# Ten column products of the last chunk moved from VectorE to ScalarE and GpSimd, with seven more row sums on GpSimd

## The diff under test

Of the column steps from 104 to 184 of the last chunk every fifth, ten in all, is shared: ScalarE copies `u` to the `prod` buffer, which frees `u`, and GpSimd multiplies the `prod` buffer in place, in two halves. Sums over such a product are issued six steps after it instead of four. In the stretch from the first to the last of these steps every third row sum left to ScalarE goes to GpSimd, seven in all. ScalarE's row sums are held back where a shared step comes within two steps. The counts of `prod_ready`, which VectorE raises, leave out the shared steps (`multiplied`).

```diff
+SHARED_FROM, SHARED_TO, SHARED_EVERY = 104, 184, 5
+SHARED_LAG = 2
...
+SHARED = [(CHUNKS - 1) * N + n for n in COLUMNS[CHUNKS - 1] if SHARED_FROM <= n < SHARED_TO][SHARED_EVERY - 1::SHARED_EVERY]
+def multiplied(x):
+    return x + 1 - sum(y <= x for y in SHARED)
+def shared_before(x):
+    return sum(y <= x for y in SHARED)
...
     on_pool = set(others[POOL_EVERY - 1::POOL_EVERY])
+    late = [x for x in others if SHARED[0] - POOL_EVERY <= x <= SHARED[-1] and x not in on_pool]
+    on_pool.update(late[1::3])
...
+def sum_at(c, j):
+    last = COLUMNS[c][last_product(c, j)]
+    late = any(c * N + COLUMNS[c][x] in SHARED for x in range(last_product(c, j - 1) + 1 if j else 0, last_product(c, j) + 1))
+    return last + LAG + (SHARED_LAG if late else 0)
...
-            while sums and sums[0][0] * N + COLUMNS[sums[0][0]][last_product(*sums[0])] + LAG <= c * N + n:
+            while sums and sums[0][0] * N + sum_at(*sums[0]) <= c * N + n:
                 add_sum()
...
-            while j < len(order) and steps < HOLD and order[j][0] not in ("transpose", "top", "turn", "copy z"):
+            while j < len(order) and steps < HOLD and order[j][0] not in ("transpose", "top", "turn", "copy z") and not shared(order[j]):
...
-        if o[0] in ("transpose", "top", "copy z") and (i + 1 == len(order) or order[i + 1][0] != "top"):
+        if (o[0] in ("transpose", "top", "copy z") or shared(o)) and (i + 1 == len(order) or order[i + 1][0] != "top"):
...
+    for x in SHARED:
+        place = max(i for i, o in enumerate(out) if o[0] + (o[3] if o[1] == "reduce" else 0) / 2 <= x + 1.5) + 1
+        out.insert(place, (x + 1, "multiply", x))
...
+            def multiply_shared(x):
+                c, n = divmod(x, N)
+                step, m = STEPS[c][n], COLUMNS[c].index(n)
+                pool.wait_ge(u_copied, SHARED.index(x) + 1)
+                pool.wait_ge(emb_ready, turned(c, step, part_of(c, n)) + 1)
+                t = emb_at(c, banks_of(step)[0])
+                for h in (0, 1):
+                    product = prod[:, (c * N_COLUMNS + m) % PRING, h, :]
+                    last = nc.gpsimd.tensor_tensor(product, product, emb[:, t + h if step[0] == "half" else t, :], ALU.mult)
+                last.then_inc(shared_ready, 1)
...
+            def copy_shared(c, n, o):
+                m = COLUMNS[c].index(n)
+                act.wait_ge(u_ready, c * N + n + 1)
+                act.wait_ge(sums_done, PRODUCT_SUMMED[c * N_COLUMNS + m - PRING])
+                nc.scalar.activation(prod[:, (c * N_COLUMNS + m) % PRING, :, :], u[:, BUFFER[o], :, :], ACT.Copy
+                                     ).then_inc(u_copied, 1)
...
-                if o[0] == "pairs":
+                if o[0] == "pairs" and not shared(o):
                     multiply(o[1], o[2], o)
...
-                if last[0] == "pairs":
-                    pe.wait_ge(prod_ready, last[1] * N + last[2] + 1)
+                if shared(last):
+                    pe.wait_ge(u_copied, shared_before(last[1] * N + last[2]))
+                elif last[0] == "pairs":
+                    pe.wait_ge(prod_ready, multiplied(last[1] * N + last[2]))
...
-                pe.wait_ge(prod_ready, c * N + COLUMNS[c][last_product(c, j)] + 1)
+                at = c * N + COLUMNS[c][last_product(c, j)]
+                pe.wait_ge(prod_ready, multiplied(at))
+                if shared_before(at):
+                    pe.wait_ge(shared_ready, shared_before(at))
```

More of the change, by code:

```diff
@@ L612, in make_order, with shared @@
     return out
+def shared(o):
+    return o[0] == "pairs" and o[1] * N + o[2] in SHARED
 def make_room(order):
@@ L738, in pair_tower @@
         prod_ready = sem("prod_ready")
+        u_copied = sem("u_copied")
+        shared_ready = sem("shared_ready")
         sums_done = sem("sums_done")
@@ L820, in reduce_row @@
                 if i == 0:
-                    pool.wait_ge(prod_ready, at + 1)
+                    pool.wait_ge(prod_ready, multiplied(at))
                     if c >= 2 and at == min(x for x in ON_POOL if x >= c * N):
@@ L839, in _ @@
                     gather(*o[1:])
+                elif o[0] == "multiply":
+                    multiply_shared(o[1])
                 else:
@@ L868, in copy_emb @@
                 if emb_before(c, i) is not None:
-                    act.wait_ge(prod_ready, emb_before(c, i) + 1)
+                    act.wait_ge(prod_ready, multiplied(emb_before(c, i)))
                 at = samples(c, q)
@@ L914, in reduce_rows @@
             def reduce_rows(c, n):
-                act.wait_ge(prod_ready, c * N + n + 1)
+                act.wait_ge(prod_ready, multiplied(c * N + n))
                 r = ON_SCALAR.index(c * N + n)
@@ L955, in copy_top @@
                     act.dma_start(y[c, :, :], ysb[0:P:TILE, :]).then_inc(out_stored, 16)
+            def copy_shared(c, n, o):
[4 more added lines that the diff above has]
+                                     ).then_inc(u_copied, 1)
             for o in ORDER:
-                if o[0] == "transpose":
+                if shared(o):
+                    copy_shared(o[1], o[2], o)
+                elif o[0] == "transpose":
                     copy_emb(o[1], o[2], o[3], o)
@@ L1068, in reduce_row @@
             def reduce_row(c, n):
-                dve.wait_ge(prod_ready, c * N + n + 1)
+                dve.wait_ge(prod_ready, multiplied(c * N + n))
                 if c >= 2 and c * N + n == min(x for x in ON_VECTOR if x >= c * N):
```

## What the kernel has to compute

```python
e = jnp.stack([tbl_f[ids[:, f]] for f in range(40)], axis=1)   # (2048, 40, 64)
i_idx, j_idx = np.triu_indices(40, k=1)
viW = jnp.einsum('bpd,pde->bpe', e[:, i_idx, :], W)            # W: (780, 64, 64)
z = jnp.einsum('bpe,bpe->bp', viW, e[:, j_idx, :])
h = jnp.concatenate([z, dense_ctx], axis=1)                    # (2048, 796)
h = jnp.maximum(h @ W_top1 + b_top1, 0.0)                      # 512
h = jnp.maximum(h @ W_top2 + b_top2, 0.0)                      # 256
y = h @ W_top3                                                 # (2048, 1)
```

## The kernel as it stood

| | |
|---|---|
| time, median of 3 runs | 1139.94 us (1136.76 to 1141.43) |
| profiled execution, its own time | 1142.98 us |
| its span in the profile | 1140.3 us |
| TensorE (PE) busy | 1114.8 us, 98% |
| VectorE (DVE) busy | 958.9 us, 84% |
| ScalarE (ACT) busy | 861.1 us, 76% |
| GpSimd (POOL) busy | 740.7 us, 65% |
| granted TensorE clock, mean | 0.993 |

### One profiled run, no edit

The page is one execution under the profiler, slowest core; times in us unless marked ns, Lnnn a source line. Parts: engine busy times, 40 slices in busy tenths (PEclk is TensorE's granted clock), DMA queues, the critical chain, the costliest instruction groups (busy, mean ns, idle before and its releaser), DMA issues.

```text
span 1140.3 us, 52519 instructions
## 1 busy us (share of the span) xinstructions
PE 1114.8 (98%) x21300; PEld 515.5 (45%) x21300; DVE 958.9 (84%) x841; ACT 861.1 (76%) x6611; POOL 740.7 (65%) x891
## 2 busy tenths in 40 slices
PE   8799999999999999999999999999999999999999
PEld 4357766565643333333465333333355333333333
DVE  5889899999759689999977868999985878999970
ACT  2966668999949479999876655698983756699971
POOL 7766677777757447888887645788885656422310
PEclk9889999999999999999999999999999999999999
DMA  6445444555322333233222322233232233222000
GB/s 185 132 138 130 120 124 132 132 132 139 77 69 75 87 96 77 71 88 78 80 69 63 83 81 84 73 87 79 71 80 57 74 83 95 57 60 66 21 2 18
DMA packets 60956, 98.79 MB, mean 87 GB/s; under 512 B 17061, under 2 KB 17077, under 8 KB 60714
## 3 DMA queue, kind: packets, MB, share of 16 engines
q1 hardware_dynamic: 35876, 65.08, 19.0%
q0 software_dynamic: 20224, 20.75, 9.6%
q10 hardware_dynamic: 4614, 9.61, 2.6%
HBM read 95.37 MB, written 0.01 MB: 84 GB/s over the span
## 4 chain that ended last, share of the span: by engine, by line
PE 85%; ACT 7%; POOL 2%; issue 2%; DVE 2%; DMA 1%; DVEq 0%
PE u L1182 34%; PE u L1168 20%; PE zacc L1196 17%; PE u L1238 7%; ACT row_prod L926 7%; PE u L1111 3%; PE u L1255 2%; POOL gathered L812 2%; DVE prod L1066 1%; DMA gathered<-tbl,index 1%; PE u L1226 1%; POOL first_fields L812 1%; DVE row_prod L1035 0%; PE u L1214 0%; ACT emb L880 0%
## 5 line engine op out<-in xcount | busy, mean ns | idle before, releaser
L926 ACT ACTIVATE row_prod<-row_prod 128x64 f32<-128x64 f32 x3248 | 776.5, 243 | 54.1 <-DVE row_prod L1035 53.5
L1066 DVE TENSOR_TENSOR prod<-u,emb 128x1024 f32<-128x1024 f32 x496 | 588.0, 1214 | 79.4 <-PE u L1182 77.9
L812 POOL DMA_INDIRECT gathered<-tbl,index x512 | 486.7, 951 | 215.4 <-issue 109.2
L926 ACT ACTIVATION_READ_ACCUMULATOR row_prod<-row_prod 128x1 f32 x3248 | 615.3, 189 | 0.0
L1182 PE MATMUL u<-emb,weights 64*32 64x512 f32 (+1 forms) x9760 | 527.7, 509 | 3.0 <-DVE prod L1066 1.6
L1168 PE MATMUL u<-row_weights,emb 64*32 64x512 f32 (+5 forms) x5632 | 336.4, 519 | 7.1 <-ACT emb L880 2.2
L1182 PEld LDWEIGHTS u<-emb,weights 64*32 64x32 f32 x9760 | 206.1, 107 | 234.7 <-issue 116.1
L1035 DVE TENSOR_TENSOR row_prod<-u,first_fields 128x1024 f32<-128x1024 f32 x203 | 246.5, 1214 | 45.1 <-PE u L1168 44.4
L1196 PE MATMUL zacc<-prod,band 64*32 64x512 f32 (+1 forms) x4960 | 279.5, 504 | 0.7 <-DVE prod L1066 0.5
L834 POOL TENSOR_TENSOR row_prod_p<-row_prod_p 128x512 f32<-128x512 f32 (+4 forms) x210 | 129.4, 616 | 97.0 <-DVE row_prod_p L1035 91.0
L1168 PEld LDWEIGHTS u<-row_weights,emb 64*32 64x32 f32 x5632 | 115.3, 107 | 146.5 <-issue 52.0
(11 more groups left out here) (41 smaller groups left out, 184.1 us busy)
## 6 DMA issues: line engine op xcount, KB each, us to landing
weights<-w_pairs SPq DMA_DIRECT2D x155, 256.0 KB
row_weights<-w_rows SPq DMA_DIRECT2D x90, 256.0 KB
gathered<-tbl,index POOLq DMA_INDIRECT x512
w12s<-w_top ACTq DMA_DIRECT2D x8, 832.0 KB
w12s<-w_top ACTq DMA_DIRECT2D x4, 512.0 KB
first_fields<-tbl,index POOLq DMA_INDIRECT x120
h<-tbl SPq DMA_DIRECT2D x2, 224.0 KB
h<-tbl ACTq DMA_DIRECT2D x2, 224.0 KB
```

The lines of the kernel that those rows point to most:

```text
L812: pool.indirect_dma_start(out=to, out_offset=None, in_=tables[2 * t + e], in_offset=bass.IndirectOffsetOnAxis(ap=index[:, col:col + 1].bit ...
L926: last = nc.scalar.activation(x, x, ACT.Copy, accum_out=row_sums[:, c % 2, s, q:q + 1])
L1066: nc.vector.tensor_tensor(result, products, x, ALU.mult).then_inc(prod_ready, 1)
```

## Forecast, written ahead of the run

The prediction took TensorE as the bound, 21 blocks of 0.86 us filling 18.06 of 18.10 us a period; gains 0.2 + 0.7 = 0.9 us gave 1139.0 us. Predicted time 1139.2 us, range 1136.0 to 1143.5.

## Measured

The kernel needs nearly the same time, 0.32% more.

| | before | after |
|---|---|---|
| time, median | 1139.14 us (1135.88 to 1141.43, 23 runs) | 1142.63 us (1139.92 to 1145.41, 23 runs) |
| ratio, with 95% interval | | 1.0032 (1.0024 to 1.0040) |
| profiled execution: own time, span | 1142.98, 1140.3 us | 1141.73, 1139.9 us |
| last transposes of chunk 4 to start of its last sum | 1104.52 - 994.34 = 110.18 us | 1103.98 - 989.89 = 114.09 us |

The kernel became 3.5 us slower. The spans hide it: the profiled execution of after reached the last transposes of chunk 4 (the last group of `u<-ident,gathered` on TensorE) 4.45 us earlier than that of before, in a part of the kernel that the change leaves alone. So the place to compare is the stretch from those transposes, which TensorE starts 12 us ahead of the first shared step, to the start of the last sum.

The account below looks back on a forecast made before the run.

Parts of the forecast that it names:

- TensorE's work stays as it is: About 1000 to 1090 us: TensorE keeps 21 blocks of 0.86 us a period, so nearly all 12 us taken from VectorE lies off the path.
- Short waits in a few of the ten: At the later sums over shared products: copy, product and row sum nearly fill the room; short waits in a few at most.
- the strongest way to be slower: At shared steps: ScalarE or GpSimd is in a row sum, TensorE waits about 1 us, ten times, giving 1150 us; slower: 0.11.
- the worst order: Before a later sum: copy 1.03, product 2.6 and one GpSimd row sum 3.4, together 7.0 us, against about 6.8 us left.
- Moving the work off VectorE is worth next to nothing: Periods of about 1000 to 1090 us: the gain there is only TensorE's remaining wait, 0.04 us in each of five periods.
- The wait before the last sum: TensorE's wait of 0.51 us and a little issue time before the last sum goes, as VectorE arrives without a backlog.
- both terms of the 0.9 us of gain: 0.2 us from TensorE's waits in five periods plus 0.7 us from the wait before the last sum.
- The prices: Forecast times per operation in the shared stretch: copy about 1.03 us, GpSimd product two halves of 1.29, GpSimd row sum 3.4.

## Afterwards

### Why the prediction was wrong

The change made the kernel slower by 0.32% (1142.63 against 1139.14 us, interval 0.24 to 0.40%), where 0.9 us less was forecast. The time lay inside the range and within 0.5%, but the direction was wrong. The main cause is the places of the sums: only the sums over a shared product were issued two steps later, and that turned an even order on TensorE (three or four steps between two sums) into one with runs of one, five and six steps. Put into the old kernel alone, with nothing shared, these places lengthen the stretch from the last transposes to the last sum from 110.18 to 112.93 us; made even in the new kernel, with all the sharing kept, they shorten it from 114.09 to 111.31. So they cost 2.75 to 2.78 us of the 3.91, with or without the sharing.

- **"TensorE's work stays as it is", so at most short waits.** This is the step that failed. The work stayed, 21 blocks of 0.86 us in a period of 16 steps and 5 sums, but its order did not, and the order was what let TensorE (0.86 us for a step) and VectorE (1.13 us from start to start) run together with three buffers `u`: a sum is the time in which VectorE catches up. The period went from 18.10 to 18.69 us (18.64 and 18.73 in turn; the 0.09 us between them are a sum that waits for GpSimd in every second period). The prediction looked at the six steps of delay only as room for GpSimd.
- **"Short waits in a few of the ten", the strongest way to be slower.** Its mechanism, ScalarE in a row sum when a shared step comes, occurred at the first shared step: there ScalarE came from a copy of `z` and two row sums in a row, and TensorE stood for 1.36 us. With that one step left to VectorE the stretch is 1.01 us shorter (0.37 us had been hidden behind it, lost at the end of a run of five steps). No other copy stopped TensorE. The other half of it, GpSimd late for the sum, was there but small: two of ten sums waited for it, 0.09 us each. With the sums four steps after all products, seven of ten waited and the kernel took 1151.02 us. The prediction put the room at 6.8 us against 7.0 in the worst order, with 3.4 us for a row sum on GpSimd; that counts five of its six additions, and all six take 3.7 us (1055.90 to 1059.59 in the trace of before), so the worst order is 7.3. It does not arise, because GpSimd's list takes the product after the fourth of the six additions (row sum from 1003.94 us, product at 1006.94, the two additions left from 1009.43).
- **The sum.** 2.78 (uneven sums) + 1.01 (first copy) = 3.79 us of the 3.91; the first copy costs 1.01 us with uneven sums (114.09 - 113.08) and with even ones (111.31 - 110.30). With both taken away the stretch is 110.30 us, 0.12 over before, and the ratio of the times 0.9999 (0.9984 to 1.0014).
- **Moving the work off VectorE is worth next to nothing.** This part was right. In the kernel with even sums and nine shared steps VectorE is busy 82 and ScalarE 69 us of 90 (before 90 and 89), and the period is 18.10 us, the same as before. 21 blocks of TensorE are 18.03 of it, so there was no more than 0.07 us a period to win (the prediction had 0.04). VectorE's 0.07 us did go; but in every second period one sum waited 0.15 us for GpSimd's product, and that the two come out equal is chance. The wait before the last sum fell from 0.51 to 0.21 us, and 0.36 us were lost at the one run of five steps that even sums keep where they begin to come later. So both terms of the 0.9 us of gain were there, but none of it was left at the end of the stretch.
- **The prices held, but for one.** Copy 1.02 us (1.03 forecast), GpSimd's product 2 x 1.29 us (2 x 1.29), and only the row sum on GpSimd was 3.7 us (3.4). VectorE's product took 1.215 us beside a GpSimd busy 69.8 of 90 us, against 1.210 beside 26.3, and GpSimd's halving addition of 512 took 1.285 against 1.286, so neither slows the other by over 1% here. The Trainium skill, "GPSIMD Engine Reference", section "3.1 Elementwise — side-by-side cycle accounting", gives about 2.6 cycles for an element of a two-input operation on GpSimd, and 4497 ns for 2048 elements of it, which is an estimate of 1.12 us for 512; this trace has 1.29 us for 512, so the estimate is 13% short. The same page of the Trainium skill, section "4.1 Engine selection", says that GpSimd has no way to PSUM; by that, each product needs the copy of 1.02 us on ScalarE. No run here tried it without.

### What to carry to other kernels

When a change delays some operations in an in-order queue, write out the queue before and after and look at the longest and the shortest run between them: with few buffers an uneven order costs time even if the work and all engines' loads are the same or lower. Before taking work off a busy engine, count the blocks of the other engine that is busy all the time; if these fill the period, the relief is worth next to nothing and mainly its side effects are measured. And when the untouched part of a kernel wanders by several microseconds from one execution to the next, compare the stretch between two landmarks in the traces: here it separated costs of 1 us that intervals of 3 us could not.

### What the runs showed of the hardware

A VectorE that has run dry loses more than its idle time. In the old kernel with the sums' places alone its steps of 1.21 us start 1.13 us apart while work is waiting; after an idle time of 0.16 us the start comes 1.38 us after the one before, 0.25 us lost, because the overlap of 0.09 us with the step ahead is gone too. TensorE's granted clock was 1.00, the upper of its two levels, in all of the stretch, before and after, so none of this is the clock.
